# B and C rows in one contiguous piece per load, and all drives on VectorE

## What was changed

The scratch in DRAM was one array of 32 rows by 1024 tokens; a load of a few rows of one region took one piece per row, of 2 KB (region 0) or 1 KB (region 1 and the own tokens). Now each region has its own block of 32 rows, so the rows of one load are adjacent and form one piece of 4 KB per partition. The store of a unit writes its 256-token part of each row in its region's block. VectorE makes all 24 + 8 drives; GpSimd's 22 are taken off its list. The orders of all engines' lists are new; the number and shape of the computing steps are the same.

```diff
     "pool": """
-pre_norm 0, pre_norm 1, beta 0, beta 1, out_norm 0, m_norm 0, out_norm 1, m_norm 1, drive 0 5, drive 0 8, drive 0 7,
-drive 0 6, out_norm 2, m_norm 2, drive 0 11, drive 0 13, drive 0 10, drive 0 12, drive 0 14, drive 1 1, drive 0 15,
-drive 1 3, out_norm 3, m_norm 3, drive 1 5, drive 1 7, drive 1 4, drive 1 2, drive 1 6, drive 2 0, drive 2 2, drive
-2 1, drive 3 1, drive 3 0, pre_norm 2, pre_norm 3, beta 2, beta 3, out_norm 4, out_norm 5""",
+pre_norm 0, pre_norm 1, beta 0, beta 1, out_norm 0, m_norm 0, out_norm 1, m_norm 1, out_norm 2, m_norm 2, out_norm
+3, m_norm 3, pre_norm 2, pre_norm 3, out_norm 4, beta 2, beta 3, out_norm 5""",
     "sp": """
-low 0, low 1, load_b 0 0, load_b 0 1, load_b 0 3, load_b 0 2, load_b 0 4, load_b 0 7, load_b 0 6, load_b 0 5, low 2,
-load_b 1 1, load_b 1 0, load_b 1 3, load_b 1 2, low 3, load_b 2 0, load_b 2 2, load_b 2 1, load_c 2 2, load_b 2 3,
-load_c 2 0, load_c 2 1, load_c 2 3, store 4, store 5""",
+low 0, low 1, load_b 0 3, load_b 0 1, load_b 0 0, load_b 0 2, load_b 0 7, load_b 0 6, load_b 0 4, load_b 0 5, low 2,
+load_b 1 2, load_b 1 0, load_b 1 1, load_b 1 3, low 3, load_b 2 1, load_b 2 2, load_b 2 0, load_b 2 3, load_c 2 0,
+load_c 2 1, load_c 2 2, load_c 2 3, store 4, store 5""",
...
     "dve": """
...
+softplus 0, silu 1, low 1, dt_read 1, ratio 1, gate 2 2, gate 2 3, softplus 1, drive 0 7, drive 0 6, gate 2 4,
+suffix 0, drive 0 1, drive 0 0, gate 2 5, drive 0 5, drive 0 2, fold 0 0, drive 0 3, fold 0 1, drive 0 4, fold 0 2,
+fold 0 3, gate 2 6, fold 0 4, fold 0 5, gate 2 7, gate 3 0, out_norm 2, fold 0 6, fold 0 7, out_apply 2, drive 0 11,
+m_norm 2, gate 3 1, fold 0 8, fold 0 9, m_apply 2, fold 0 10, drive 0 10, m_split 2, drive 0 9, fold 0 11, drive 0
+8, fold 0 12, gate 3 2, fold 0 13, fold 0 14, silu 2, drive 0 12, gate 3 3, fold 0 15, drive 0 13, low 2, drive 0
...
+drive 2 1, fold 1 10, drive 2 2, fold 1 11, drive 2 0, fold 1 12, drive 2 3, fold 1 13, drive 3 0, fold 1 14, drive
+3 1, fold 1 15, drive 3 2, join, z_silu, scan 0 2, scan 0 3, scan 0 1, scan 0 0, carry 1, carry 0, carry 3, seen 0
+0, carry 2, seen 0 1, seen 0 3, seen 0 2, scan 1 1, scan 1 0, y_gate 0, seen 1 0, m_add 0, pre_norm 2, pre_apply 2,
+seen 1 1, scan 1 2, drive 3 3, seen 1 2, scan 1 3, route_top 2, seen 1 3, route_rest 2, y_gate 1, gate 4 0, m_add 1,
...
+            def units_of(u):
+                return REGIONS[region_of(u)] if u < OWN else (OWN,)
+
+            def kept_rows(units):
+
+                n = 2 * NS * W
+                piece = bc_dram[n * units[0]:n * (units[0] + len(units))]
+                return piece.rearrange("(n t) -> n t", n=2 * NS)
+
             def load_bc(u):
                 sync.wait_ge(xdbl_read, u + 1)
-                sync.dma_start(bc_dram[:, W * u:W * u + W], bc_rows).then_inc(bc_stored, 16)
+                units = units_of(u)
+                at = W * units.index(u)
+                sync.dma_start(kept_rows(units)[:, at:at + W], bc_rows).then_inc(bc_stored, 16)
...
-                src = bc_dram[row:row + n, W * units[0]:W * units[0] + tokens].rearrange("(a n) t -> a n t", a=1)
-                sync.dma_start(loaded_part(name, r, i, tokens),
-                               src.to_broadcast([P, n, tokens])).then_inc(loaded_by(name, r, i)[0], 16)
+                src = kept_rows(units)[row:row + n, :].rearrange("(a n) t -> a (n t)", a=1)
+                sync.dma_start(bc[:, load_slot(name, r, i), :], src.to_broadcast([P, 4 * W])).then_inc(
+                    loaded_by(name, r, i)[0], 16)
...
-    args.append(nc.dram_tensor("bc_scratch", (2 * states, tokens), F32, kind="Internal").ap())
+    args.append(nc.dram_tensor("bc_scratch", (2 * states * tokens,), F32, kind="Internal").ap())
```

More of the change, by code:

```diff
@@ L50 @@
     "pe": """
[L51 to L75, removed]
-    "act": """
-turn_x 0, split 0, split 1, split 2, split 3, route_top 0, w1 0 0 0, w1 0 0 1, w1 0 0 2, w1 0 0 3, w1 0 1 0, w1 0 1
@@ L78 @@
[L78 to L102, removed]
@@ L103 @@
-w1 5 5 3, w1 5 6 0, w1 5 6 1, w1 5 6 2, w1 5 6 3, w1 5 7 0, w1 5 7 1, w1 5 7 2, w1 5 7 3""",
-    "dve": """
[L105 to L108, removed]
@@ L109 @@
-0, gate 1 5, gate 1 6, gate 1 7, out_norm 1, out_apply 1, m_norm 1, gate 2 0, m_apply 1, m_split 1, softplus 0, silu
-1, low 1, dt_read 1, gate 2 1, gate 2 2, ratio 1, gate 2 3, softplus 1, suffix 0, drive 0 1, drive 0 2, drive 0 0,
-gate 2 4, gate 2 5, fold 0 0, drive 0 3, fold 0 1, drive 0 4, fold 0 2, gate 2 6, fold 0 3, gate 2 7, fold 0 4, fold
-0 5, fold 0 6, out_norm 2, gate 3 0, gate 3 1, out_apply 2, m_norm 2, fold 0 7, m_apply 2, m_split 2, fold 0 8,
-drive 0 9, fold 0 9, fold 0 10, silu 2, fold 0 11, fold 0 12, low 2, fold 0 13, fold 0 14, fold 0 15, gate 3 2, fold
@@ L114 @@
-0 16, fold 0 17, gate 3 3, ratio 2, fold 0 18, gate 3 4, fold 0 19, dt_read 2, softplus 2, drive 1 0, gate 3 5, fold
-0 20, fold 0 21, gate 3 6, fold 0 22, fold 0 23, gate 3 7, fold 0 24, out_norm 3, fold 0 25, fold 0 26, out_apply 3,
-m_norm 3, fold 0 27, m_apply 3, m_split 3, fold 0 28, fold 0 29, suffix 1, fold 0 30, fold 0 31, silu 3, fold 1 0,
-fold 1 1, low 3, fold 1 2, fade, fold 1 3, dt_read 3, ratio 3, fold 1 4, fold 1 5, softplus 3, fold 1 6, z_silu,
-fold 1 7, fold 1 8, fold 1 9, fold 1 10, fold 1 11, fold 1 12, fold 1 13, fold 1 14, fold 1 15, drive 2 3, join,
@@ L119 @@
-drive 3 2, scan 0 1, scan 0 2, scan 0 3, carry 2, scan 0 0, carry 3, carry 0, carry 1, seen 0 0, seen 0 1, seen 0 2,
-seen 0 3, scan 1 2, scan 1 0, y_gate 0, seen 1 0, m_add 0, pre_norm 2, pre_apply 2, scan 1 1, seen 1 1, drive 3 3,
-seen 1 2, route_top 2, scan 1 3, seen 1 3, route_rest 2, y_gate 1, m_add 1, gate 4 0, gate 4 1, pre_norm 3, gate 4
-2, pre_apply 3, gate 4 3, gate 4 4, route_top 3, route_rest 3, gate 4 5, gate 4 6, gate 4 7, out_norm 4, out_apply
-4, gate 5 0, gate 5 1, gate 5 2, gate 5 3, gate 5 4, gate 5 5, gate 5 6, gate 5 7, out_norm 5, out_apply 5""",
+columns, turn_x 0, w1 0 0 0, w1 0 0 1, w1 0 0 2, logits 0, w1 0 0 3, w1 0 1 0, w1 0 1 1, w1 0 1 2, w1 0 1 3, w1 0 2
@@ new lines @@
+0, w1 0 2 1, w1 0 2 2, w1 0 2 3, w2 0 0, w2 0 1, turn_cw 0, w1 0 3 0, base 0, w2 0 2, w1 0 3 1, w1 0 3 2, w1 0 3 3,
+w1 0 4 0, w1 0 4 1, w1 0 4 2, w1 0 4 3, turn_x 1, w2 0 3, w1 0 5 0, w1 0 5 1, w1 0 5 2, turn_x 2, w1 0 5 3, w1 0 6
+0, w1 0 6 1, w1 1 0 0, w1 1 0 1, w2 0 4, w1 0 6 2, w1 1 0 2, w1 0 6 3, turn_x 3, w2 0 5, logits 1, w1 0 7 0, w1 0 7
+1, w1 0 7 2, w1 0 7 3, w1 1 0 3, w2 0 6, w2 0 7, w1 1 1 0, w1 1 1 1, w1 1 1 2, w1 1 1 3, w1 1 2 0, w1 1 2 1, turn_cw
+1, w2 1 0, base 1, w2 1 1, w1 1 2 2, m_turn 0, w1 1 2 3, w1 1 3 0, w1 1 3 1, w1 1 3 2, w1 1 3 3, w2 1 2, w2 1 3, w1
@@ new lines @@
+1 4 0, w1 1 4 1, w1 1 4 2, w1 1 4 3, w1 1 5 0, turn_cw 2, w1 1 5 1, in_x 0, w2 1 4, w1 1 5 2, x_proj 0, w1 1 5 3, w1
+1 6 0, dt_proj 0, w1 1 6 1, w1 1 6 2, w1 1 6 3, w1 1 7 0, w1 1 7 1, w1 1 7 2, w2 1 5, w1 1 7 3, w1 2 0 0, w1 2 0 1,
+w2 1 6, base 2, w2 1 7, w1 2 0 2, w1 2 0 3, w1 2 1 0, w1 2 1 1, w1 2 1 2, w1 2 1 3, w1 2 2 0, w2 2 0, w2 2 1, m_turn
+1, w1 2 2 1, w1 2 2 2, w1 2 2 3, in_x 1, w1 2 3 0, w1 2 3 1, w1 2 3 2, w1 2 3 3, w1 2 4 0, w1 2 4 1, x_proj 1,
+dt_proj 1, w2 2 2, w2 2 3, w1 2 4 2, w1 2 4 3, w1 2 5 0, w1 3 0 0, turn_cw 3, w1 2 5 1, w1 2 5 2, w2 2 4, w1 3 0 1,
@@ new lines @@
+w1 3 0 2, w1 2 5 3, w1 3 0 3, w1 2 6 0, w1 3 1 0, w1 3 1 1, w1 2 6 1, w2 2 5, w1 2 6 2, w1 2 6 3, w1 3 1 2, base 3,
+w1 2 7 0, w1 2 7 1, w1 2 7 2, w1 2 7 3, w2 2 6, w2 2 7, w2 3 0, w1 3 1 3, w1 3 2 0, w1 3 2 1, w1 3 2 2, w1 3 2 3, w1
+3 3 0, w2 3 1, w1 3 3 1, w1 3 3 2, w1 3 3 3, m_turn 2, w2 3 2, w1 3 4 0, w1 3 4 1, w1 3 4 2, in_x 2, w2 3 3, w1 3 4
+3, x_proj 2, w1 3 5 0, w1 3 5 1, w1 3 5 2, w1 3 5 3, dt_proj 2, w1 3 6 0, w2 3 4, w1 3 6 1, w1 3 6 2, w1 3 6 3, w1 3
+7 0, w1 3 7 1, w1 3 7 2, w2 3 5, w1 3 7 3, w2 3 6, w2 3 7, m_turn 3, in_x 3, x_proj 3, dt_proj 3, in_z, ysum 0 0,
@@ new lines @@
+ysum 0 1, ysum 0 2, ysum 0 3, out_proj 0, ysum 1 0, turn_x 4, w1 4 0 0, w1 4 0 1, w1 4 0 2, w1 4 0 3, ysum 1 1, w1 4
+1 0, w1 4 1 1, logits 2, w1 4 1 2, w1 4 1 3, w1 4 2 0, w1 4 2 1, w1 4 2 2, w1 4 2 3, w1 4 3 0, w1 4 3 1, w1 4 3 2,
+ysum 1 2, w1 4 3 3, w1 4 4 0, w1 4 4 1, w1 4 4 2, w2 4 0, ysum 1 3, w1 4 4 3, w1 4 5 0, turn_cw 4, out_proj 1, base
+4, w2 4 1, w2 4 2, w1 4 5 1, w1 4 5 2, w1 4 5 3, w1 4 6 0, w1 4 6 1, w1 4 6 2, turn_x 5, w2 4 3, logits 3, w1 4 6 3,
+w2 4 4, w1 5 0 0, w1 4 7 0, w1 5 0 1, w1 4 7 1, w1 5 0 2, w1 4 7 2, w1 4 7 3, w1 5 0 3, w2 4 5, w1 5 1 0, w2 4 6, w2
@@ new lines @@
+4 7, turn_cw 5, w1 5 1 1, w1 5 1 2, w1 5 1 3, w1 5 2 0, base 5, w1 5 2 1, w1 5 2 2, w1 5 2 3, w2 5 0, w1 5 3 0, w2 5
+1, w1 5 3 1, w1 5 3 2, w1 5 3 3, w2 5 2, w1 5 4 0, w2 5 3, w1 5 4 1, w1 5 4 2, w1 5 4 3, w1 5 5 0, w1 5 5 1, w1 5 5
+2, w1 5 5 3, w2 5 4, w2 5 5, w1 5 6 0, w1 5 6 1, w1 5 6 2, w1 5 6 3, w1 5 7 0, w1 5 7 1, w1 5 7 2, w1 5 7 3, w2 5 6,
+w2 5 7""",
+    "act": """
+split 0, split 1, turn_x 0, split 2, w1 0 0 0, w1 0 0 1, w1 0 0 2, w1 0 0 3, w1 0 1 0, w1 0 1 1, w1 0 1 2, w1 0 1 3,
```

(42 more changed lines are left out.)

2 lines of the change are left out of this document (added).

## What the kernel has to compute

```python
x = x + 0.5 * ffn(layernorm(x))        # 8 experts, top 2, erf gelu, layernorm at the end
x = x + mamba(layernorm(x))
x = x + 0.5 * ffn(layernorm(x))        # the same weights
# x: 2 x 1024 x 128

def mamba(h):                          # 256 channels, 16 states, dt rank 64
    x, z = split(h @ in_proj_w)
    x = silu(causal_conv(x) + conv_b)
    dt_low, Bm, Cm = split(x @ x_proj_w, [64, 80])
    dt = softplus(dt_low @ dt_proj_w + dt_bias)
    A = -exp(A_log)
    def step(h, u_t, dt_t, B_t, C_t):
        h = exp(dt_t * A) * h + dt_t * B_t * u_t
        return h, einsum('bdn,bn->bd', h, C_t)
    y = scan(step) + D_param * x
    return (y * silu(z)) @ out_proj_w
```

## Baseline

| | |
|---|---|
| time, median of 3 (range) | 299.78 us (298.01 to 300.49) |
| the profiled execution's own time; its span | 299.79 us; 297.4 us |
| span of the cores | 286.2 to 297.4 us |
| busy: PE, DVE, ACT, POOL | 203.5, 177.8, 180.5, 73.2 us |
| chain of waits, share of the span: loads of B and C | 22% |
| chain of waits: POOL drive, DVE drive (scan) | 5%, 3% |
| load of B or C (512 KB), issue to landing, x20 | 13.3 us median |
| DVE scan (L911), mean of 8 | 2295 ns |
| DVE gate (L745, 128 columns), mean of 80 | 345 ns |
| DVE L758 (128 columns) and L893 (32 columns), between 110 and 202 us, mean | 1066 and 2071 ns |
| DVE product with C (L477, 128x1024), median | 1225 ns |

### One profiled run, no edit

The page is one execution under the profiler, slowest core; times in us unless marked ns, Lnnn a source line. Parts: engine busy times, 40 slices in busy tenths (PEclk is TensorE's granted clock), DMA queues, the critical chain, the costliest instruction groups (busy, mean ns, idle before and its releaser), DMA issues.

```text
span 297.4 us, 4481 instructions; the slowest of 8 cores (286.2 to 297.4 us)
## 1 busy us (share of the span) xinstructions
PE 203.5 (68%) x1457; PEld 187.6 (63%) x1457; DVE 177.8 (60%) x493; ACT 180.5 (61%) x417; POOL 73.2 (25%) x68
## 2 busy tenths in 40 slices
...
GB/s 131 254 256 148 19 3 2 0 7 0 2 1 47 119 134 134 115 25 17 69 61 4 71 72 42 64 57 72 72 76 76 67 45 1 2 0 0 11 1 9
DMA packets 17426, 17.00 MB, mean 57 GB/s; under 512 B 1806, under 2 KB 14076, under 8 KB 17404
## 3 DMA queue, kind: packets, MB, share of 16 engines
...
## 4 chain that ended last, share of the span: by engine, by line
PE 30%; DMA 25%; DVE 16%; issue 13%; POOL 7%; ACT 5%; SPq 2%; POOLq 0%; DVEq 0%; ACTq 0%
DMA bc<-bc_scratch 22%; PE work L1189 9%; POOL drive L467 5%; PE work L1106 3%; PE work L1172 3%; DVE drive L911 3%; PE work L1108 3%; PE work L1107 3%; ACT hid L991 2%; PE p_mix L1106 2%; PE p_mix L1108 2%; PE p_mix L1107 2%; DMA bc_scratch<-xdbl 2%; SPq L540 2%; DVE acc L745 1%
## 5 line engine op out<-in xcount | busy, mean ns | idle before, releaser
L991 ACT ACTIVATE hid<-work,cols 128x256 f32<-128x256 f32 (+1 forms) x192 | 70.7, 440 | 33.1 <-PE work L1108 21.2
L1189 PE MATMUL work<-w,hid 128*128 128x128 f32 x640 | 78.0, 276 | 0.0
L1189 PEld LDWEIGHTS work<-w,hid 128*128 128x128 f32 x640 | 74.4, 192 | 0.6 <-issue 0.3
L467 POOL TENSOR_TENSOR drive<-dtu,bc 128x1024 f32<-128x1024 f32 x17 | 43.4, 2581 | 57.4 <-issue 30.3
L1062 ACT ACTIVATE p_y<-after,a_neg 128x512 f32<-128x512 f32 (+1 forms) x64 | 34.7, 575 | 19.1 <-DVE drive L881 18.4
L1106 PE MATMUL work<-x_hi,w_hi 128*128 128x256 f32 x128 | 41.8, 326 | 6.5 <-ACT hid L991 5.0
L745 DVE SCALAR_TENSOR_TENSOR acc<-work,cw,acc 128x128 f32<-128x128 f32 x80 | 24.6, 345 | 24.0 <-PE work L1189 23.1
L1108 PE MATMUL work<-x_hi,w_lo 128*128 128x256 f32 x128 | 37.4, 292 | 0.0
L1107 PE MATMUL work<-x_lo,w_hi 128*128 128x256 f32 x128 | 37.3, 291 | 0.0
L881 DVE SCALAR_TENSOR_TENSOR drive<-p_y,drive 128x512 f32<-128x512 f32 (+1 forms) x64 | 33.1, 550 | 5.5 <-ACT p_y L1062 3.0
L1077 ACT ACTIVATE decay<-dt_own,a_neg 128x128 f32<-128x128 f32 x64 | 19.0, 387 | 26.8 <-DVE drive L911 26.8
...
## 6 DMA issues: line engine op xcount, KB each, us to landing
bc<-bc_scratch SPq DMA_DIRECT2D x20, 512.0 KB, 13.3
...
```

The source lines that it names most:

```text
L467: return ops.tensor_tensor(dst, x, b, ALU.mult)
L991: s.activation(hid_part(f, e, m), bank(("w1", f, e, m))[:, 0:P * PASSES[f][1]], ACT.Gelu, bias=b1_col[:, e * M + m:e * M + m + 1]).then_in ...
L1189: last = t_.matmul(bank(step)[:, j * D:j * D + D], hid_part(f, e, m)[:, j * P:j * P + P], w2[:, e, m, :], start=m == 0, stop=m == M - 1)
```

## On the chip

The edit saved 7.4% of the run time.

The changed kernel takes 277.74 us (277.34 to 278.08), against 300.13 us for the kernel before: a ratio of 0.926, with an interval of 0.921 to 0.931. The profiled execution took 277.86 us, its span 275.8 us. The forecast was 283 us.

A forecast was written before the change was run, and what follows sets the result against it. Transfers of B and C and VectorE were taken to bound the kernel's middle. First y_gate at about 229.5 instead of 247.9 us, the 50 us behind it staying, gave 18 us gain; less 1.5 allowance, about 283 us, range 274 to 291.

The forecast's parts named there:

- That the transfers bound, and that the gain comes behind 202.6 us: VectorE only waits from 202.6 to 221.7 us; waits for B and C go, first y_gate at 229.5 instead of 247.9.
- That the eight own loads end before the folds do: Own tokens' B and C: a 512 KB load takes 3.4 us or less instead of 7, all eight ending before the folds.
- Why the loads get faster: Loads of B and C: a piece costs about the same time at either size, so 4 KB pieces give at least 154 GB/s.
- What the drives cost VectorE: VectorE from 110 us: GpSimd's drives added at 1.22 us each, 91 us of work, 8 idle, folds and drives end near 209.
- The relief beside an idle GpSimd: VectorE operations that look stretched beside GpSimd (L758, L893) get shorter, taking off about 6 us.
- the sum: After folds and drives: join and silu 1.1, six scans, carries 0.5, four products with C; 20.3 us to y_gate at about 229.5.
- allowance of 1.5 us: Added to the forecast time for order losses of a serial queue: 1.5 us.
- That the drives belong in the same change: GpSimd's 22 drives (17 + 5) move to VectorE at 1.22 us each instead of 2.37.
- The rival that 4 KB reads get no faster: 4 KB reads stay at 76 GB/s, last C at 242, extra VectorE work delays third dt: about 304 us; slower 0.03.

## Review

### Why the time came out so, and which steps of the prediction held

**The main cause.** The own tokens' B and C rows came from DRAM at 74 GB/s with the DMA engines 98% busy; now the eight loads land a median of 6.0 us after their issue instead of 15.9, at up to 335 GB/s. Before, VectorE stood still from 202.6 to 221.7 us for B and up to 4 us at a time for C. The scratch layout alone, in the kernel before and with GpSimd's 22 drives kept, took 275.68 us against 296.34 (ratio 0.930, 0.924 to 0.937), so it carries the whole gain of the full change (0.926, 0.921 to 0.931). With the layout changed for the own tokens' eight loads only, the ratio was 0.939 (0.933 to 0.946).

**That the transfers bound, and that the gain comes behind 202.6 us: held.** The last own dt * u started at 191.4 us instead of 192.7, the first y_gate (the step after the sum over the states) at 227.5 instead of 247.9.

**That the eight own loads end before the folds do: failed, without a cost.** The last fold of the changed kernel ended at 204.8 us. The DMA engines were idle from 196 to 204 us (a share of 0.02), and the last loads, of C, moved from 204 to 212 us: there are five buffers, and each further load waited for a drive on VectorE to free one. The first product with C started at 216.1 us, so nothing waited for them.

**Why the loads get faster: this step failed.** The prediction said that a piece costs about the same time at 1 KB and at 2 KB, and therefore that 4 KB pieces give 154 GB/s or more. The best stretches had 335 to 339 GB/s, and the reason was another: with pieces of 1 KB as before, only packed 64 bytes apart, the own loads ran at 281 GB/s and the kernel took 273.97 us against 300.56. The comparison of 1 KB with 2 KB in the old scratch had compared two reads of rows 4096 bytes apart, and nothing near. That the forecast time was near the measured one in spite of this is luck: the forecast needed only a rate of 154 GB/s or more, and a layout meant to make the pieces larger also put the rows next to each other. The Trainium skill, "DMA: Bandwidth & Descriptors", section "Why small descriptors are slow (HBM only)", puts a small fixed overhead on each packet and calls joining them worthwhile only up to 256 B. The packed run with 1 KB pieces agrees, at 281 GB/s. What in DRAM makes distant rows slow stays open: with rows 4160 instead of 4096 bytes apart the kernel took 290.4 to 297.1 us, and single cores moved 104 GB/s at a DMA share of 0.82 and 120 at 0.96. No run varied the distance at other values.

**What the drives cost VectorE: held, mis-sized a little.** The prediction counted 91 us of work from 110 us on, 8 us of idling and an end near 209 us. VectorE was idle for 7.3 us up to 202.6, and the last drive before the join ended at 206.0 us, which leaves 88.7 us of work. The relief beside an idle GpSimd was rightly sized: over the whole kernel the operation that was L758 fell from 6.0 to 3.2 us, the two softplus products from 7.4 to 5.5, and the 32-column product from 2.1 to 0.2, 6.6 us together where 6 were forecast. Part of the rest is that operations queued behind each other overlap: three products of 1.23 us end in 3.49. From the last drive's end to y_gate 21.5 us passed, not 20.3: VectorE waited 2.2 us for TensorE's sums over the states, which the sum lacked. TensorE had been busy for 1.2 of the 20 us from 196 to 216; its granted clock was 0.50, the lower level of 1.2 GHz, from 196 to 222 us and 0.89 on average from 222 to 227.5. So the first y_gate came 2.0 us before its forecast. Together with 1.2 us less behind y_gate and an allowance of 1.5 us that was not needed, this makes most of the 5 us between 283 and 277.7.

**That the drives belong in the same change: the prediction priced them but did not ask what they bring.** They bring nothing here. The layout alone took 274.8 to 278.4 us, the full change 277.3 to 278.1; the two were not run side by side and their ratios overlap, so a loss of about 2 us is likely and not shown. In the two traces the first y_gate came at 223.6 us with the layout alone and at 227.5 with the full change. Without the new layout the drives on VectorE made it 318.9 to 325.1 us against 296.3. How much of that is their own is open: most cores of the profiled execution ran at a granted clock of 0.75 to 0.83 there, and the one at 0.869 ended at 292.2 us, where the cores of the kernel before ended at 280.4 to 295.7. And with five own drives given back to GpSimd in the changed kernel, some cores ran at a granted clock of about 0.78 in every execution, and those at 0.87 became about 2 us slower (276.3 to 278.1 us against 272.7 to 275.3). A likely reason is that VectorE's and ScalarE's lists were laid out for each other: VectorE now waited for ScalarE, 2.35 and 1.85 us at two places. So 1.22 us less work on the busiest engine was not 1.22 us less time.

**The rival that 4 KB reads get no faster** than 76 GB/s, with about 304 us, fell with 335 GB/s.
